# A stage of eight experts: every expert on every token, against each expert on its own tokens in tiles of 128 rows

## The edit

Each expert gets only the rows of the tokens that chose it. The four slots are four groups g. Per group:

1. *Route.* `pick_experts` (DVE) finds the two chosen experts of each token as 0/1 masks by two match-replaces, with the two weights (`row_weight`). `ranks` (TensorE) counts, by matmuls with a strictly triangular matrix and with ones, how many rows of the same expert stand ahead of each row. `place_rows` (DVE) rounds each expert's count up to whole tiles of 128 and gives each row its place (`row_number`) and each tile its expert (`tile_expert`), as integers. A group has room for 15 tiles: 8 of rows and up to 7 of padding.
2. *Scatter.* GpSimd issues two indirect transfers per tile of tokens (128 rows of 512 bytes), which write each normed row to its two places in DRAM (`rows_there`, cleared with zeros at the start).
3. *Fetch.* SP reads the 15 tiles back in one transfer (`rows_in`, 960 KB). Ahead of each use u (one tile with one expert; 60 uses) it reads the expert's number from SBUF into a register and loads that expert's W1, W2 and b1, 128 x 1028 words, into one of four buffers (`expert_weights`). The weights no longer stay in SBUF.
4. *Compute.* In chunks of up to four tiles TensorE turns the rows (`turn_rows`), DVE copies them. Per use 4 up matmuls and 4 down matmuls of 128 columns; ACT takes the Gelu in four operations of 128 columns; DVE copies a chunk's result (`rows_done`) and SP stores it to DRAM (`rows_out`).
5. *Gather.* GpSimd issues two indirect transfers per tile of tokens that read the two result rows of each token; `add_rows` (DVE) multiplies by the two weights, adds to X and takes the statistics.

Groups 0 and 1 are routed inside the convolution's steps 20 to 28, groups 2 and 3 inside the expert loop (at uses 0 to 11). `add_rows` of slot 0 and 1 stands in the loop, that of slots 2 and 3 behind it; the layer norm of all four slots and `own_heads` now come behind the loop. Many semaphores of the third block are merged with those of the second (`qb2_done` and others), without a change in what waits for what. Cut to its core:

```diff
+GROUPS = [(0, 4), (4, 4), (8, 4), (12, 4)]
+ROOM = [2 * n + E - 1 for _, n in GROUPS]           # 15
+W_WORDS = 2 * HID + 4
...
+WB = [piece(W_WORDS) for _ in range(4)]
...
@@ sync
+            for g in range(NG):
+                sp.dma_start(rows_there[g].rearrange("(i p) c -> p i c", p=P),
+                             zeros.unsqueeze(1).to_broadcast([P, ROOM[g], C])).then_inc(zeroed, 16)
+            def expert_weights(u):
+                sp.wait_ge(rows_placed, next(g for g in range(NG) if u < FIRST_USE[g + 1]) + 1)
+                if u >= 4:
+                    sp.wait_ge(ffn_down_done, u - 3)
+                e = sp.value_load(tile_expert[0:1, u:u + 1], min_val=0, max_val=E - 1)
+                sp.dma_start(WB[u % 4], a["experts"][bass.ds(e, 1)].rearrange("e p w -> (e p) w"))\
+                  .then_inc(weights_in[u % 4], 16)
+            def rows_in(g):
+                sp.wait_ge(scattered[g], 2 * GROUPS[g][1] * 16)
...
+                sp.dma_start(XG[g % 2][:, 0:ROOM[g], :], rows_there[g].rearrange("(i p) c -> p i c", p=P)).then_inc(xg_in, 16)
+            def rows_out(q):
...
+                sp.wait_ge(y_ready, q + 1)
+                if q >= 1:
+                    sp.wait_ge(y_stored, 16 * q)
+                sp.dma_start(rows_back[g]..., YS[q % 3]...).then_inc(y_stored, 16)
+            def first_experts():
+                for u in range(4):
+                    expert_weights(u)
+                rows_in(0)
+                for u in range(USES):
+                    if u + 4 < USES:
+                        expert_weights(u + 4)
+                    if u + 5 in FIRST_USE[:NG]:
+                        rows_in(FIRST_USE.index(u + 5))
+                    for q in range(len(CHUNKS)):
+                        if u == CHUNKS[q][-1]:
+                            rows_out(q)
@@ gpsimd
+            def scatter(t):
+                for k in range(2):
+                    g.indirect_dma_start(rows_there[i], bass.IndirectOffsetOnAxis(ap=row_number[:, k, t:t + 1], axis=0),
+                                         XT[:, t, :], None).then_inc(scattered[i], 16)
...
+            pool.wait_ge(zeroed, 16 * NG)
+            pool.wait_ge(rows_placed, 1)
+            for t in range(0, 4):
+                scatter(t)
+            ln_pow(1, 2)
...
+            gather(0)
+            gather(1)
             ln_pow(2, 0)
+            gather(2)
+            ln_pow(2, 1)
             shift(0, 2, 0, bnrow[:, 1, :])
+            shift(0, 2, 1, bnrow[:, 1, :])
+            pool.wait_ge(ffn_up_done, USES)
...
+            gather(3)
+            ln2_shift(2)
+            ln2_shift(3)
@@ tensor
+            def ffn_up(u):
+                pe.wait_ge(xgt_ready, q + 1)
+                pe.wait_ge(weights_in[u % 4], 16 * (u // 4 + 2))
+                if u >= 3:
+                    pe.wait_ge(ffn_gelu_done, u - 2)
                 for hc in range(4):
+                    last = mm(PB[u % 3][:, hc * P:hc * P + P], WB[u % 4][:, hc * P:hc * P + P],
+                              XGT[q % 3][:, i * P:i * P + P], start=True, stop=True)
+            def ffn_down(u):
+                pe.wait_ge(ffn_gelu_done, u + 1)
+                if q >= 2:
+                    pe.wait_ge(y_ready, q - 1)
+                for hc in range(4):
+                    last = mm(PB[3 + q % 2][:, i * P:i * P + P], H[u % 3][:, hc * P:hc * P + P],
+                              WB[u % 4][:, HID + hc * P:HID + hc * P + P], start=hc == 0, stop=hc == 3)
+            turn_rows(0)
+            ffn_up(0)
+            for u in range(USES):
+                if u + 1 < USES:
+                    ffn_up(u + 1)
+                if u == CHUNKS[q][-1] - (1 if len(CHUNKS[q]) < 4 else 2) and q + 1 < len(CHUNKS):
+                    turn_rows(q + 1)
...
+                ffn_down(u)
@@ scalar
+                if u == 3:
+                    router_act(0, 2, ...)
+                if u == 9 and NG == SLOTS:
+                    router_act(0, 3, (3,))
@@ vector
+                if c in (21, 26):
+                    router_start(0, c // 26, slice(4 * (c // 26), 4 * (c // 26) + 4), PB[7])
+                if c in (22, 27):
+                    pick_experts(c // 27)
+                if c in (25, 28):
+                    place_rows(c // 28)
...
+            for q in range(len(CHUNKS)):
+                if q + 1 < len(CHUNKS):
+                    turned_rows(q + 1)
+                if q == 0:
+                    route_start(2)              # router_start and pick_experts
+                rows_done(q)
+                if q == 0:
+                    place_rows(2)
+                if q == 1 and NG == SLOTS:
+                    route_start(3)
+                if q == 2 and NG == SLOTS:
+                    place_rows(3)
...
+                if q == 10:
+                    add_rows(0)
+                if q == len(CHUNKS) - 2:
+                    ln_apply(2, 0)
+                    add_rows(1)
+            ln_apply(2, 1)
+            for s in range(2, SLOTS):
+                add_rows(s)
+                ln_apply(2, s)
```

More of the change, by code:

```diff
@@ L323, in metaformer @@
         ffn_down_done = S("ffn_down_done")
-        ffn_added = S("ffn_added")
+        zeroed = S("zeroed")
+        experts_picked = S("experts_picked")
+        ranked = S("ranked")
+        rows_placed = S("rows_placed")
+        scattered = [S(f"scattered{g}") for g in range(NG)]
+        xg_in = S("xg_in")
+        xg_turned = S("xg_turned")
+        xgt_ready = S("xgt_ready")
+        y_ready = S("y_ready")
+        y_stored = S("y_stored")
         fb_done = S("fb_done")
@@ L684, in downsample, with ranks @@
                     last.then_inc(down_done, 1)
+            def ranks(g):
+                t0, n = GROUPS[g]
+                bank, o = RANKS[g]
+                end = o + E * (n + 1)
+                pe.wait_ge(mods_in, 16)
+                pe.wait_ge(experts_picked, g + 1)
+                m = picked2[:, E * (t0 + g):E * (t0 + g + n + 1)]
+                mm(PB[bank][:, o:end], W["rows_above"], m, start=True, stop=False)
+                for k in range(1, n + 1):
+                    last = mm(PB[bank][:, o + E * k:end], ones[:], m[:, 0:E * (n + 1 - k)], start=False, stop=k == n)
+                last.then_inc(ranked, 1)
             pe.wait_ge(filters_up, 1)
@@ new lines, in _, with chunk_of, turn_rows @@
+            ln_turn(1, 2, PB[6])
+            pe.wait_ge(x_after_conv, SLOTS)
+            def chunk_of(u):
+                return next(q for q, c in enumerate(CHUNKS) if u in c)
+            def turn_rows(q):
+                g = CHUNK_GROUP[q]
+                if q >= 1:
+                    pe.wait_ge(xgt_ready, q)
+                pe.wait_ge(xg_in, 16 * g + 16)
+                for i, u in enumerate(CHUNKS[q]):
+                    last = tr(PB[5][:, i * P:i * P + P], XG[g % 2][:, u - FIRST_USE[g], :], ident)
+                last.then_inc(xg_turned, 1)
@@ L763, in _ @@
+                if 0 <= s < SLOTS and u == CHUNKS[q][2]:
+                    expert_biases(s)
+                if u == 30:
+                    pe.wait_ge(fb_added, SLOTS)
                     pe.wait_ge(setup_dve, 1)
@@ new lines, in rows_done, with add_rows @@
+            def rows_done(q):
+                n = P * len(CHUNKS[q])
+                dve.wait_ge(ffn_down_done, CHUNKS[q][-1] + 1)
+                if q >= 3:
+                    dve.wait_ge(y_stored, 16 * (q - 2))
+                v.tensor_copy(YS[q % 3][:, 0:n], PB[3 + q % 2][:, 0:n]).then_inc(y_ready, 1)
+            def add_rows(s):
+                dve.wait_ge(gathered[s], 16 * 2 * TILES)
+                done = {}
+                for k in range(2):
+                    for t in range(TILES * s, TILES * s + TILES):
+                        if k:
+                            after(done[t])
+                        done[t] = mark(v.scalar_tensor_tensor(X[:, t, :], G[:, t, k, :],
+                                                              row_weight[:, t, k:k + 1], X[:, t, :],
+                                                              ALU.mult, ALU.add))
+                after(done[TILES * s + TILES - 1])
+                ln_stats(2, s)
```

527 lines of the change are left out of this document (315 added, 212 removed).

## The program it belongs to

```
E, K, H = 8, 2, 512                     # experts, chosen per token, hidden width
h      = layernorm(x)                   # (2048, 128)
probs  = softmax(h @ Wg)                # (2048, 8)
w, i   = top_k(probs, 2);  w /= w.sum(-1) + 1e-6
y_e    = gelu(h @ W1[e] + b1[e]) @ W2[e] + b2[e]
x      = x + sum over the 2 chosen experts of w * y_e
```

## The kernel as it stood

| what | value |
|---|---|
| three timed runs | median 987.94 us (986.72 to 990.4) |
| the profiled execution | 988.28 us, span of its profile 986.3 us |
| mean granted TensorE clock | 0.92 of full speed |
| TensorE busy | 842.2 us (85%), 4689 matmul instructions |
| DVE, ACT, GpSimd busy | 572.5 us, 367.1 us, 197.8 us |
| moved by DMA | 46.00 MB, 47 GB/s over the span |

### One profiled run, no edit

How to read it: one execution, slowest core, us unless ns; L and a number is a source line. 1 busy time by engine, 2 the same in 40 slices (tenths; PEclk the granted TensorE clock), 3 DMA queues, 4 the chain that set the end, 5 groups by cost and what they waited for, 6 DMA issues and landing times.

```text
span 986.3 us, 13502 instructions
## 1 busy us (share of the span) xinstructions
PE 842.2 (85%) x4689; PEld 636.1 (64%) x4689; DVE 572.5 (58%) x2105; ACT 367.1 (37%) x742; POOL 197.8 (20%) x258
## 2 busy tenths in 40 slices
PE   7999999999999999995866699878877677587868
PEld 5886777777777799985532588645555454363436
DVE  8984222122212345249576403369999989999773
ACT  1005434334333412220100112158868567465321
POOL 4101000010000100002011100235655544443300
PEclk9999999999999999996787799879988879788988
DMA  9600000000000035660000050000000002001020
GB/s 365 263 1 1 1 1 1 1 1 1 1 1 1 0 126 196 243 248 0 1 0 0 1 203 23 1 1 1 1 1 1 1 1 44 0 12 40 17 43 22
DMA packets 6739, 46.00 MB, mean 47 GB/s; under 512 B 632, under 2 KB 1656, under 8 KB 3984
## 3 DMA queue, kind: packets, MB, share of 16 engines
q1 hardware_dynamic: 6672, 45.14, 12.8%
HBM read 44.04 MB, written 1.10 MB: 46 GB/s over the span
## 4 chain that ended last, share of the span: by engine, by line
PE 62%; DVE 22%; issue 7%; POOL 5%; ACT 3%; DMA 0%; DVEq 0%; POOLq 0%; ACTq 0%
PE PB L727 12%; PE PB L716 11%; PE PB L843 5%; PE PB L1029 5%; DVE X L1962 3%; PE PB L681 3%; PE PB L671 3%; POOL arena L622 3%; PE PB L1207 2%; DVE arena L2213 2%; DVE top L2224 2%; PE PB L967 2%; DVE arena L2227 2%; DVE top L2208 2%; PE PB L630 1%
## 5 line engine op out<-in xcount | busy, mean ns | idle before, releaser
L1832 DVE SCALAR_TENSOR_TENSOR X<-PB,comb,X 128x128 f32<-128x128 f32 x128 | 36.0, 344 | 169.9 <-PE PB L727 169.9
L1402 ACT ACTIVATE arena<-PB,arena 128x512 f32<-128x512 f32 x128 | 87.4, 687 | 120.3 <-PE PB L716 120.1
L727 PEld LDWEIGHTS PB<-arena 128*128 128x128 f32 x1024 | 118.5, 192 | 11.0 <-issue 10.4
L727 PE MATMUL PB<-arena 128*128 128x128 f32 x1024 | 119.9, 276 | 0.0
L716 PE MATMUL PB<-XN,arena 128*128 128x512 f32 x256 | 115.6, 594 | 2.2 <-ACT arena L1402 2.2
L622 POOL TENSOR_TENSOR arena<-arena 128x512 f32<-128x512 f32 x64 | 81.3, 1271 | 120.9 <-ACT arena L1656 120.9
L475 POOL TENSOR_TENSOR lnrs<-lnve,mhalf 128x4 f32<-128x4 f32 x20 | 20.4, 1019 | 401.1 <-DVE lnve L1694 401.0
L1116 PE MATMUL PB<-ring 128*128 128x256 f32 x256 | 79.9, 442 | 16.7 <-ACT arena L1648 16.1
L1341 PE MATMUL PB<-w_first,arena 128*128 128x128 f32 x256 | 47.1, 314 | 46.0 <-POOL arena L622 45.6
L1656 ACT ACTIVATE arena<-arena,nmx 128x256 f32<-128x256 f32 x128 | 58.2, 506 | 57.5 <-DVE arena L2227 57.1
L1341 PEld LDWEIGHTS PB<-w_first,arena 128*128 128x128 f32 x256 | 33.2, 159 | 70.7 <-POOL arena L622 64.2
(11 more groups left out here) (273 smaller groups left out, 1486.0 us busy)
## 6 DMA issues: line engine op xcount, KB each, us to landing
ring<-in_taps_dram SPq DMA_DIRECT2D x12, 1536.0 KB, 6.9
ring<-in_taps_dram SPq DMA_DIRECT2D x7, 1792.0 KB, 7.3
arena<-in_stage_dram SPq DMA_DIRECT2D x1, 4176.0 KB, 22.7
arena<-comb_rows SPq DMA_DIRECT2D x6, 512.0 KB, 6.2
w_later<-in_later_dram SPq DMA_DIRECT2D x1, 2951.5 KB, 13.3
XN<-in_x_dram SPq DMA_DIRECT2D x4, 256.0 KB, 4.9
out_dram<-XN SPq DMA_DIRECT2D x3, 256.0 KB, 2.2
arena<-in_mods_dram SPq DMA_DIRECT2D x1, 534.0 KB, 23.5
```

Source lines behind the costliest of these rows:

```text
L727: last = mm(PB[3 + d % 2][:, t * P:t * P + P], H[d % 2][hc][:, t * P:t * P + P], W["W2"][:, d % E, hc, :], start=hc == 0, stop=hc == 3)
L1402: A(H[d % 2][c % 4], PB[c % 3][:], ACT.Gelu, bias=W["b1"][:, c % 32:c % 32 + 1])\
```

## Expected

The prediction took TensorE to bound the kernel before. Head +17.2, experts -81.4 and tail +16.6 sum to -47.6 us, from 988.3 to 940.7, so 941 us; range 905 to 990, the forecast's own 915 to 968.

## Timing with the edit

The edit saved 4.1% of the run time.

The changed kernel takes **949.43 us** (median of four runs, 943.85 to 958.79), the kernel before 987.46 us beside it on the same chip: a ratio of **0.9588, 95% interval 0.9527 to 0.9649**. The ratio is that of the means of the fast executions: it leaves out the slow one of 958.79 us and counts a fifth, of 946.56, so it is not the quotient of the two medians (0.9615). The forecast was 941.

The account below looks back on a forecast made before the run.

Parts of the forecast that it names:

- 114 + 21: Expert loop if TensorE paces it: 60 uses at 1.90 us plus stalls, 135 us; total 917; chance 0.14.
- Head: Stretch up to the first up matmul: convolution's end, routing, scatters and row read end at 96.5 us, +17.2.
- VectorE's own path to the first up matmul: Head: DVE finishes the convolution, choice and placing and adds the last result at 93.1 us, before the rows.
- rival of dear transfers: Indirect transfers take 2.7 us each, so head and tail gain 11.2 us each: 963 us; chance 0.08.
- GpSimd held up by DVE: Head: scatter issues wait for DVE, so the first up matmul comes at 105.5: 950 us; chance 0.05.
- a trip of 5.1: Expert loop: from freed buffer until TensorE sees new weights 5.1 us, giving 2.33 us a use, 140 us.
- What is not hidden: Expert loop stalls: routing 8 us, rows ahead of weights 9, biases, last logits and set-up 4.
- Routing inside the loop: Expert loop: routing groups 2 and 3 makes weights late, some 2 and 6 us, 8 in all.
- Tail: Last down matmul to next stage: last slot's store, gathers, additions and normalizing take 25.5 us against 8.9, +16.6.
- the +3 for the clock: Tail: TensorE, having mostly idled, resumes at 1.2 GHz, adding 3 us.
- The slower rival: Expert loop: SP's serial queue is the bound, 3.4 us a use, 1005 us in all; chance 0.15.
- The clock: Expert loop: gaps in every use drop TensorE to 1.2 GHz, period 2.96 us, +38, 979 us; chance 0.08.

Follow-up runs that it names:

- the number first: Against the changed kernel, SP reads the expert's number before waiting for the free buffer, not after; 943.5 us, 0.9533 of the kernel before.
- five buffers: Against the changed kernel, five weight buffers instead of four; 940.1 us, 0.9503 of the kernel before.
- weights once: Against the changed kernel, weight loads of uses 4 to 59 left out, computing with the first four uses' weights; 922.22 us, 0.9319 of the kernel before.
- the rows nine uses ahead: Against the changed kernel, the next group's rows are issued nine uses ahead of its first use, not five; 950.69 us, 0.9601 of the kernel before.
- the last version: Changed kernel with expert's number read before the buffer wait, five weight buffers and rows issued nine uses ahead; 924.62 us, 0.9336 of the kernel before.

## Afterwards

### Why the prediction was right, and the term that was too small

*TensorE's work and the rest of the span.* Right: 60 uses without weight waits take 136.7 us where 114 + 21 stood for them, and nothing moved behind the tail. (Two sums of the prediction are off by 0.1 to 0.2 us: 88.5 + 6.5 is 95.0, and 15.5 + 2.26 + 1.5 is 19.3. Nothing hangs on them.)

*Head.* +18.1 against +17.2, with some luck: errors of about 1 us each cancel. The indirect transfers were the unknown, put at 1.3 us between 0.38 and 2.7. GpSimd's timeline shows them (start, length, idle before):

```profile
76.47 1.76 POOL L625 DMA_INDIRECT rows_there<-XT,row_number  x1 [14.17 <-DVE tile_expert L2009]
...
81.45 0.96 POOL L625 DMA_INDIRECT rows_there<-XT,row_number  x1 [0.30 <-issue]
82.72 0.96 POOL L625 DMA_INDIRECT rows_there<-XT,row_number  x1 [0.30 <-issue]
```

Their pitch is 1.26, and the last lands 3.28 us after its start against 1.3 + 2.0; the first two issues took longer, and the last has landed at 89.8 against 88.5. The rows land in 5.56 us against 6.5, and their turn takes 1.10 at a granted clock of 0.50 against 0.44. VectorE's own path to the first up matmul, forecast for 93.1, was done at 93.27 and not the last, as forecast. The rival of dear transfers (2.7) falls. So does GpSimd held up by DVE: the pitch of 1.26 holds while DVE is busy 6.17 of the 6.62 us from 79.88 to 86.50. The Trainium skill's rule of the shared port ("SBUF — State Buffer", section "SBUF: two separate sides") speaks of VectorE operations that hold that port. No run here shows which operations do, so these issues neither confirm the rule nor contradict it. The first two took 1.76 and 1.35 us; why was not tried.

*The loop.* The mechanism is shown: the trip paces the loop, and shortening it (the number first), covering it (five buffers) or taking it away (weights once) each shortened the waits and the time. **The step that failed is its size**: I put the period at 2.33 us from a trip of 5.1. The transfer was the mis-sized part: I took 3.5 us between two load sizes plus 0.4 for sharing; it took 4.5 at the median, up to 7.7. The register read, put at 1.0, was less:

```profile
76.59 3.73 SPq L499 DMA_DIRECT2D arena<-in_experts_dram  x4
```

Four loads without a buffer to wait for span 3.73 us, so (3.73 - 0.33)/3 = 1.13 us apart, of which 0.33 is the issue: 0.8 for read and wait. In the loop an issue starts 0.81 us behind the end of the down matmul that frees its buffer (207.96 to 208.77), the handoff included; with the number read first this is 0.18 (206.26 to 206.44). So the read alone is some 0.63 us, which agrees with the Trainium skill's floor of about 600 ns ("DMA: Bandwidth & Descriptors", section "Latency and other measured facts"). The trip is then 0.8 + 4.5 + 0.1 = 5.4, and with the restart of 0.23 once in three uses, which I had left out, the period is (5.4 + 1.79 + 0.11 + 0.23)/3 = 2.51. The timeline has 2.53 in five uses; from 234.77 to 266.57 the last twelve steps take 2.65 each. The 45 uses of groups 1 to 3 took 127.6 us (142.49 to 270.09). For them stood 45 x 2.33, 3 each for the two group changes in that stretch, and 4 for biases and set-up: 115. Of the 12.7 more, 45 x 0.18 = 8.1 are the period and some 3 the clock behind those two group changes (5.9 us of work at 0.50); some 1.6 us I can't assign.

*What is not hidden.* The rows at group changes: 9 forecast, 8.8 measured. But a pause cost more than its length: the clock behind the three, some 4.6 us by estimate, is a term that the sum didn't have. Routing inside the loop: 8 forecast, about right in size and wrong in place. I had DVE's choice for group 3 ahead of the copy that SP's next store waits for; it stands behind it. What the chain shows instead in the first fifteen uses is ACT's table switches for the Exp and back (the one back at 107.43), and the ranks and the placing of a group ahead of the copy for TensorE's next use:

```profile
107.43 1.28 ACT L1579
...
115.53 0.88 PE PB L837 x8
...
119.59 0.60 DVE arena L2086
...
120.23 1.17 PE PB L890 x8
```

With the weights out of the way (weights once) the sixteenth use still starts 39.0 us after the first, where 15 x 1.9 = 28.5 would do: 10.5 us, with the ranks and the last logits in them.

*Tail.* +15.6 against +16.6. The gathers take 284.21 - 274.35 = 9.9 us, and TensorE waited 8.37 us for slot 2's normalizing, which stands behind them. Two links of the path were others. The gathers start behind GpSimd's shift of slot 1, which waits for DVE's normalizing behind its last copy, and not behind the store alone. And the chain does not end with slot 3's multiply-adds, as forecast, but with slot 2's head, which I had "inside":

```profile
275.24 1.99 PE L975 MATMUL PB<-w_later,XN 128*128 128x256 f32 x8 [0.74 <-ACT XN L1528]
...
291.21 1.11 DVE L1892 TENSOR_SCALAR XT<-X,lnmv,lnrs 128x128 f32<-128x128 f32 x4 [1.13 <-POOL lnrs L571]
```

Slot 1's eight matmuls, ahead of TensorE's wait, take 1.99 us at a clock of 1.00. Slot 2's, behind it, take 3.78 (288.26) at 0.50, and two more matmuls follow to 293.42, while slot 3 is normalized at 292.32. So the +3 for the clock was about right in size, and that the tail came out within 1 us is in part luck.

*The slower rival* (SP's queue, 1005) needed a trip of 7.5 us. Single loads took up to 7.7 us to land, but the trip was 5.4 at the median. *The clock* had a mean of 0.96 in the loop: it held 1.00 through the short gaps from 205.95 to 218.61, and fell behind the three group changes.

### What to carry to other kernels

When work is cut by fetching what it needs, the loop that was bound by an engine can become bound by a trip. In a list ordered like this one its period is (trip + the consumer's work)/(buffers - 1): size the trip from transfers that run beside the loop's own traffic, not alone. Keep reads, waits and other transfers out of the trip before adding a buffer, and try an edit again when another has given slack: the rows nine uses ahead were worth nothing with four buffers and some 8 us (7.8 by the medians) with five and the number read first. A wait list that is nearly empty doesn't mean that the trip is covered, because a wait costs more than the list shows: here some 0.2 us for each restart, and behind some of them 3 us of work and more at half the clock.

### What the runs showed of the hardware

- A 256 KB store in rows of 512 bytes landed in 5.7 us at the median among the loop's loads, and in 2.4 where the weight loads were left out; its nearest row before was 2.2. The 514 KB load grew in the same way, from 4.5 us with four buffers to 5.2 in the last version, while the queue moved more (227 to 267 GB/s). That each is slower because more are in flight together is my reading of these figures.
- The 960 KB of zeros written from one 512-byte row per partition landed in 15.0 us, four such beside one another at the start of the kernel; the 960 KB read back took 6.8.
- The granted clock was 0.50 in the 2.7 to 3.2 us of work behind waits of 2.79, 2.24 and 3.73 us in the changed kernel, and 1.00 at all three group changes of the kernel without weight loads, where TensorE waited 1.2 us at most and never for rows.
- A register read of one word from SBUF by SP cost 0.63 us of the trip (0.81 against 0.18 from the freed buffer to the issue).
- Six executions of the changed kernel beside one another spread over 9.8 us (949.78 to 959.54), five of the last version over 4.5 (922.63 to 927.1), and six of the kernel without weight loads over 6.6 (917.61 to 924.17). What spreads them was not tried.
